# Moving half of the shared experts' work into the routing stage of a two-layer decoder

## The chip, the cores and the metric

The kernel runs on one core of a Trainium2 chip. The metric is the device time of one execution in microseconds (us). A core has five engines that run side by side and meet at semaphores: TensorE (PE in the profile) multiplies into PSUM, VectorE (DVE) and ScalarE (ACT) work on tiles, GpSimd (POOL) works on tiles in SBUF and issues indirect transfers, and SyncE (SP) issues transfers. In the kernel they are called `pe`, `dve`, `act`, `pool` and `sp`.

## What is computed

The reference is a decoder of two layers over 4 sequences of 512 tokens of width 512 (2048 tokens in all), in float32. Each layer adds three blocks to x: self-attention, cross-attention on a context, and a mixture of experts. The change touches the mixtures, the ternary weights of layer 1, and the start of layer 0's attention.

```python
# mixture, layer 1 (layer 0: 8 routed experts of 352 units in 4 groups, shared experts of 704 units)
flat = layernorm(x)
logits = flat @ router_w.T
scores = softmax(logits)
_, topk_idx = top_k(logits + router_bias, 2)
combine = renormalized scores at topk_idx, 0 elsewhere
for e in range(16):
    h = silu(flat @ Wu[e]) * (flat @ Wg[e])
    out = out + combine[:, e:e + 1] * (h @ Wd[e])
out = out + silu(flat @ Su) * (flat @ Sg) @ Sd     # shared experts: every token
x = x + out

# ternary weights of layer 1's attention, in groups of 128
scale = mean(abs(w), group); q = clip(round(w / scale), -1, 1); w_ternary = wb + (q * scale - wb)
```

## The kernel before

The kernel is a sequence of stages (`decoder`); each has its own tiles and semaphores, a program per engine, and ends with a barrier of all engines (line 117). T = 2048 tokens are NT = 16 tiles of P = 128; S = 512, D = 512, KD = D / P = 4. A product in full precision is split into high and low parts of type float32r and takes three matmuls (`three_passes`, line 87): high x high, high x low, low x high. `pipeline` (line 66) runs `step` for rising bases with a hardware loop in the middle, `unrolled` (line 81) without one; `st.live(j)` says that item base - j is in stage j, and the order of the blocks in `step` is the order on the engine's queue.

A mixture (`mixture`, line 3033) has three stages. `SharedWeights` stay in SBUF through all of them.

`route_phase` (line 2206). SP loads x, the constants and zeros for the table of slots. GpSimd loads the shared experts' weights in six pieces and splits each into high (L2353) and low (L2355). VectorE takes the statistics of x (L133, L135), then runs the norm loop over 16 tiles: the normalized tile xn (L2435), which SP stores (L2333) and TensorE transposes (L2397); ScalarE copies the high part of the transposed tile (L2377) and VectorE makes the low part (L2441). xn and the PSUM tiles have two buffers each. Behind the loop TensorE multiplies with the router's weights, four groups of 512 tokens, 12 matmuls each (L2406), VectorE copies the logits (L2476), and TensorE transposes them back (L2410). Then comes VectorE's chain of decisions, each step waiting for the one before (`then`): softmax, the two best experts, at which it lets TensorE make the rank sums (L2416, L2417), and from these (L2502 on) each token's slot (L2519), the weights (L2526) and the plan (L2536). GpSimd scatters the tokens' numbers to their slots, 32 indirect transfers (L2364). With `last_job`, which only layer 0 has, every engine then runs the ternary job before the stage ends.

`ternary_job` (line 1824) makes layer 1's ternary weights from 10 row tiles of 128x512: SP loads the rows (L1871), ScalarE casts them to bfloat16 (L1887), VectorE has ten operations (L1924 to L1942), ScalarE casts back (L1893), TensorE transposes four blocks (L1910), ScalarE copies (L1897), SP stores (L1876). Its large tiles lie in the room of x.

`expert_phase` (line 2541) gathers the routed tokens, multiplies them by their expert and stores y. The change leaves it alone.

`shared_phase` (line 2813) goes over 16 tiles with depth 3. Per tile: TensorE transposes xn (L2959), multiplies for gate and up in two halves of the units (L2934, 48 matmuls of `m.units` columns, 352 or 256), transposes h (L2945) and multiplies down (L2971, 18 or 12 matmuls of 512 columns). ScalarE makes the high parts (L2903, L2915) and the silu (L2909, L2921). VectorE makes the low parts (L2989, L3011), h (L3005, L3018), the two weighted sums of the routed results that GpSimd gathers (L2893, L2996, L2998), and the output (L3025), which SP stores (L2881).

`paired_attention_phase` (line 799) is layer 0's self-attention. Its GpSimd queue loads the values v of each unit (L899); in the first four steps `run_side_job` follows (`context_split`, line 1538): it loads 1 MB of the context (L1550), splits it into high (L1554) and low (L1556) and stores both. SP loads queries and keys (L878, L879).

## Time and profile before

| | us |
|---|---|
| median of 3 runs | 2935.07 (2931.35 to 2936.4) |
| the profiled execution | 2944.5 |
| its span, first to last instruction | 2943.0 |
| mean granted TensorE clock | 0.865 of full speed |
| TensorE busy in the span | 2256.0 (77%) |
| VectorE busy in the span | 1760.7 (60%) |

Profile times are microseconds from the span's start, unless marked ns. Stages by the timeline: layer 0's attention from 140 to 593; layer 0's routing 992 to 1169, experts to 1492, shared stage to 1711; layer 1's routing 2344 to 2488, experts to 2778, shared stage to 2943. A row of the timeline has start, duration, engine, line, operation, output<-inputs, shape and count; in brackets stands how long the engine was idle before it and what ended that. Matmuls are pipelined: one lasts longer than the distance between the starts of two.

### The profile page before, as it was taken

The numbers are of one execution on the slowest core, as the hardware profiler recorded it, in microseconds if no ns is written. First come the engines' busy times: TensorE is split into PE (matmuls) and PEld (weight loads), VectorE is DVE, ScalarE is ACT, GpSimd is POOL, SyncE is SP. The second block draws the span as 40 slices with busy tenths as digits, with TensorE's granted clock in tenths as the row PEclk, the third lists the DMA queues.
The fourth block names the chain that finished last, engine by engine and source line by source line (L and its number), as shares of the span: only waits on it lengthen the run. The fifth ranks groups of instructions, "written<-read, shape, count | busy, mean of one in ns | idle before, by whom it ended". The sixth has DMA issues, their size and how long they took to land. (4 is left out here: it accounts for less than half of the span.)

```text
span 2943.0 us, 43587 instructions
## 1 busy us (share of the span) xinstructions
PE 2256.0 (77%) x12528; PEld 1610.9 (55%) x12528; DVE 1760.7 (60%) x3183; ACT 1224.7 (42%) x1720; POOL 1176.6 (40%) x1136
## 2 busy tenths in 40 slices
PE   5669999966999231899989946699767840999899
PEld 4523333334666120788879945355455620888798
DVE  5457888626566456788833358566237461777544
ACT  2226776633333112778821123255322210888521
POOL 1244333332344423799921102122235025788611
PEclk9858999778999555899999978699888955999999
DMA  4542221137676524444333223444254231565433
GB/s 153 174 175 84 66 64 61 42 119 240 163 181 163 164 52 79 169 132 132 98 109 107 78 105 98 109 110 111 85 178 148 79 119 39 185 200 192 152 126 104
DMA packets 259875, 363.77 MB, mean 124 GB/s; under 512 B 61368, under 2 KB 142552, under 8 KB 255912
## 3 DMA queue, kind: packets, MB, share of 16 engines
q1 hardware_dynamic: 181928, 258.84, 28.1%
q0 software_dynamic: 35584, 82.46, 9.4%
q10 hardware_dynamic: 42240, 20.98, 2.4%
q8 instruction: 60, 0.98, 0.1%
q14 instruction: 63, 0.52, 0.1%
HBM read 365.03 MB, written 113.98 MB: 163 GB/s over the span
## 5 line engine op out<-in xcount | busy, mean ns | idle before, releaser
L1028 DVE TENSOR_REDUCE attn_neg_max<-attn_s_ps 128x1 f32<-128x512 f32 x512 | 323.5, 684 | 113.0 <-PE attn_s_ps L972 112.6
L935 ACT ACTIVATE attn_probs<-attn_st_ps 128x1024 f32<-128x1024 f32 x256 | 254.5, 1024 | 170.3 <-PE attn_st_ps L953 169.5
L972 PE MATMUL attn_s_ps<-attn_k_st,attn_q_st 48*128 48x512 f32 x512 | 220.5, 515 | 54.3 <-DMA attn_k_st<-kT_parts 34.5
L972 PEld LDWEIGHTS attn_s_ps<-attn_k_st,attn_q_st 48*128 48x128 f32 x512 | 99.0, 214 | 234.1 <-DVE attn_neg_max L1028 169.5
L2778 DVE TENSOR_TENSOR ffn0experts_up_lo<-ffn0experts_up_raw,ffn0experts_up_hi 128x1408 fp32r<-128x1408 f32 x80 | 189.8, 2372 | 41.0 <-ACT ffn0experts_up_hi L2674 41.0
L2667 POOL TENSOR_TENSOR ffn0experts_dn_lo<-ffn0experts_dn_raw,ffn0experts_dn_hi 128x1536 fp32r<-128x1536 f32 x40 | 186.8, 4671 | 19.1 <-ACT ffn0experts_dn_hi L2707 17.2
L2778 DVE TENSOR_TENSOR ffn1experts_up_lo<-ffn1experts_up_raw,ffn1experts_up_hi 128x1024 fp32r<-128x1024 f32 x96 | 141.7, 1477 | 87.7 <-ACT ffn1experts_up_hi L2674 87.7
L953 PE MATMUL attn_st_ps<-attn_q_st,attn_k_st 50*128 50x512 f32 x512 | 173.6, 493 | 2.8 <-DMA attn_q_st<-attn_max_lo 2.0
L1515 DVE CUSTOM_DVE_ANT_0 attn_masked<-attn_s_ps,attn_mask 128x512 f32<-128x512 f32 (+3 forms) x256 | 120.9, 490 | 80.4 <-PE attn_s_ps L1453 78.3
L406 POOL TENSOR_TENSOR qkv_q_cos<-qkv_qkv,qkv_cos 128x640 f32<-128x640 f32 x32 | 51.1, 1597 | 267.5 <-ACT qkv_qkv L353 259.9
L991 PE MATMUL attn_o_ps<-attn_probs,attn_v 128*32 128x512 f32 x1024 | 155.6, 684 | 0.3
L2667 POOL TENSOR_TENSOR ffn1experts_dn_lo<-ffn1experts_dn_raw,ffn1experts_dn_hi 128x1024 fp32r<-128x1024 f32 x48 | 136.1, 2836 | 40.1 <-ACT ffn1experts_dn_hi L2707 40.1
L1423 ACT ACTIVATE attn_probs<-attn_st_ps 128x1024 f32<-128x1024 f32 (+3 forms) x128 | 89.7, 708 | 119.2 <-PE attn_st_ps L1440 118.4
L2674 ACT ACTIVATE ffn1experts_up_hi<-ffn1experts_up_raw 128x1024 fp32r<-128x1024 f32 x96 | 101.4, 1057 | 85.4 <-DMA ffn1experts_up_raw<-in_w_up 85.4
L1395 POOL TENSOR_SCALAR_AFFINE_SELECT attn_probs<-attn_probs 128x256 f32<-128x256 f32 x128 | 52.0, 406 | 173.7 <-ACT attn_probs L1423 173.5
L1224 PE MATMUL cross_o_ps<-cross_probs,cross_v 128*128 128x512 f32 x256 | 120.3, 592 | 0.0
L2674 ACT ACTIVATE ffn0experts_up_hi<-ffn0experts_up_raw 128x1408 fp32r<-128x1408 f32 x80 | 110.2, 1378 | 16.4 <-DMA ffn0experts_up_raw<-in_w_up 16.4
L1453 PE MATMUL attn_s_ps<-attn_k_st,attn_q_st 96*128 96x512 f32 (+3 forms) x256 | 102.4, 410 | 18.9 <-DMA attn_v<-v 13.8
L1269 DVE TENSOR_REDUCE cross_neg_max<-cross_s_ps 128x1 f32<-128x512 f32 x128 | 82.2, 678 | 46.4 <-PE cross_s_ps L1208 46.3
L1176 ACT ACTIVATE cross_probs<-cross_st_ps 128x1024 f32<-128x1024 f32 x64 | 65.5, 1024 | 99.5 <-PE cross_st_ps L1193 99.5
L1453 PEld LDWEIGHTS attn_s_ps<-attn_k_st,attn_q_st 96*128 96x128 f32 x256 | 52.4, 206 | 85.1 <-DVE attn_top L1515 54.0
L899 POOL DMA_DIRECT2D attn_v<-v x32 | 25.3, 791 | 176.6 <-PE attn_o_ps L991 115.9
(516 smaller groups left out, 7022.0 us busy)
## 6 DMA issues: line engine op xcount, KB each, us to landing
ffn0experts_up_raw<-in_w_up SPq DMA_DIRECT2D x40, 1408.0 KB
ffn1experts_up_raw<-in_w_up SPq DMA_DIRECT2D x48, 1024.0 KB
ffn0experts_dn_raw<-in_w_down SPq DMA_DIRECT2D x40, 768.0 KB
ffn1experts_dn_raw<-in_w_down SPq DMA_DIRECT2D x48, 512.0 KB
qT_parts<-qkv_qT_hi ACTq DMA_DIRECT2D x48, 256.0 KB
attn_q_st<-qT_parts SPq DMA_DIRECT2D x128, 96.0 KB
attn_q_st<-qT_parts SPq DMA_DIRECT2D x48, 256.0 KB, 3.6
ffn_y<-ffn1experts_y SPq DMA_DIRECT2D x48, 256.0 KB, 3.4
```

The costliest lines, as they stand in the source:

```text
L935: act.activation(probs[g][:, :, :], st_ps[g % 2][:, :, :], ACT.Exp, scale=scale).then_inc(exp_ready, 1)
L953: mm = pe.matmul(st_ps[g % 2][:, r, :], k_st[p][half, kc * P:(kc + 1) * P], q_st[p][half, hp, :], start=True, stop=True)
L972: pe.matmul(s1_ps[BANK[g]][:, :], q_st[p][half, hp, qt * P:(qt + 1) * P], k_st[p][half, :], start=True, stop=True).then_inc(s1_ready, 1)
L991: mm = pe.matmul(o_ps[32 * h:32 * h + 32, :], v[p][:, kc, :], probs[2 * kc + h // 2][:, h % 2, :], start=kc == 0, stop=kc == KC - 1)
L1028: dve.tensor_reduce(neg_max[p % 2][:, col:col + 1], s1_ps[BANK[g]][:, :], AX.X, ALU.max, negate=True).then_inc(s1_read, 1)
L1224: mm = pe.matmul(o_ps[:, :], v[p][:, kc, :], probs[2 * st.slot(stage, 2) + g][:, b, :], start=kc == 0, stop=kc == KC - 1)
L1423: act.activation(probs[g][:, :, q0:S], st_ps[g % 2][:, :, q0:S], ACT.Exp, scale=scale).then_inc(exp_ready, 1)
L1453: pe.matmul(s1_ps[at % 2][:, 0:keys], q_st[p][0:ROWS, h, qt * P:(qt + 1) * P], k_st[p][0:ROWS, 0:keys], start=True, stop=True).then_inc(s1 ...
L1515: dve.tensor_tensor_reduce(masked[k % 2][:, 0:keys], s1_ps[place(t, n) % 2][:, 0:keys], mask[:, S - keys:S], 1.0, 3.0 * NEG, ALU.add, ALU. ...
L2667: pool.tensor_tensor(dn_lo[p][:, :, :], dn_raw[p][:, :, :], dn_hi[p][:, :, :].bitcast(F32), ALU.subtract).then_inc(dn_lo_ready, 1)
L2674: act.activation(hi[:, chunks, :], raw[:, chunks, :], ACT.Copy).then_inc(up_hi_ready, 1)
L2778: dve.tensor_tensor(lo[:, chunks, :], raw[:, chunks, :], hi[:, chunks, :].bitcast(F32), ALU.subtract).then_inc(up_lo_ready, 1)
```

## The change

**Shared experts of eight tiles in the routing stage.** `EARLY = 8`. The norm loop takes tiles 8 to 15 first and then 0 to 7 (`tile_of`), so that the transposed tiles left in SBUF are 0 to 7. The router's blocks stand in TensorE's loop behind transposes 5, 9 and 13 and behind the loop. Behind the logits' transposes TensorE works on chunks: a chunk is up to 128 of the shared units for 512 tokens (`NCH` = 6 in layer 0, 4 in layer 1; two groups of tokens). The weights are the stationary operand, so h comes out transposed and needs no transposes. The rank sums stand behind chunk 2. The product of chunks 0 to 3 and their low parts are GpSimd's, ahead of its scatters; the rest are VectorE's, behind its decisions. The hidden parts lie in the room of x. The output, x plus the shared experts' result, goes to `x_early` in DRAM.

```diff
+    CHUNKS = [(k, c * P, min(P, U - c * P)) for k in range(2) for c in range(m.chunks)]
+    NCH = len(CHUNKS)
+    NALL = GE * NCH
+    ON_POOL = 4
+    RANKS_AFTER = 2
+    DOWN_AFTER = {min(NCH * (g + 1) + 1, NALL - 1): g for g in range(GE)}
...
         @block.sync
+            for t in range(2):
+                sp.dma_start(x_again[t][:, :], x_in[t * P:(t + 1) * P, :]).then_inc(x_again_in[t], 16)
...
+            for t in range(EARLY):
+                sp.wait_ge(out_ready, t + 1)
+                sp.dma_start(x_early[t * P:(t + 1) * P, :], out[t % 2][:, :]).then_inc(early_stored[t % 2], 16)
+                if t + 2 < EARLY:
+                    sp.dma_start(x_again[t % 2][:, :], x_in[(t + 2) * P:(t + 3) * P, :]).then_inc(x_again_in[t % 2], 16)
...
         @block.gpsimd
+            for i in range(ON_POOL):
+                if i > 0:
+                    low_part(pool, i - 1)
+                multiply(pool, i)
+            low_part(pool, ON_POOL - 1)
             pool.wait_ge(filled, 16)
             pool.wait_ge(slots_ready, 1)
...
         @block.scalar
+            for i in range(NALL):
+                n, p = rows_of(i), i % 2
+                act.wait_ge(gate_ready, i + 1)
+                if i >= 2:
+                    act.wait_ge(h_ready, i - 1)
+                act.activation(silu[p][0:n, :], gate_ps[0:n, :], ACT.Silu).then_inc(silu_ready, 1)
+                if i > 0:
+                    high_part(i - 1)
+                act.wait_ge(up_ps_ready, i + 1)
+                act.activation(up[p][0:n, :], up_ps[0:n, :], ACT.Copy).then_inc(up_ready, 1)
+            high_part(NALL - 1)
...
         @block.tensor
+                if n >= NTB and n % NTB == 1:
+                    router(n // NTB - 1)
+            router(TG - 1)
...
+            for i in range(NALL):
+                shared_up(i)
+                if i == RANKS_AFTER:
+                    pe.wait_ge(ones_set, 1)
+                    pe.wait_ge(chosen_ready, 1)
+                    pe.matmul(pre_ps, before[:, :], chosen[:, :, :], start=True, stop=True)
+                    pe.matmul(tot_ps, all_ones[:, :], chosen[:, :, :], start=True, stop=True).then_inc(ranks_ready, 1)
+                if i in DOWN_AFTER:
+                    g = DOWN_AFTER[i]
+                    for t in range(NTB * g, NTB * (g + 1)):
+                        shared_down(t)
...
         @block.vector
+            for i in range(ON_POOL, NALL):
+                if i > ON_POOL:
+                    low_part(dve, i - 1)
+                multiply(dve, i)
+                if i == NALL - 1:
+                    low_part(dve, i)
+                if i in DOWN_AFTER:
+                    g = DOWN_AFTER[i]
+                    for t in range(NTB * g, NTB * (g + 1)):
+                        early_out(t)
```

`shared_up` is 12 matmuls for gate and 12 for up (one PSUM tile each), `shared_down` 18 or 12. `multiply` is h = silu x up, `high_part` and `low_part` split it, `early_out` adds x, loaded again.

**The shared stage** goes over the eight tiles 8 to 15 and finishes one early tile in each step: its x and the two routed results are loaded and summed on VectorE (`finish_early`, two operations). The loops are unrolled.

**The ternary job** moves from layer 0's routing stage to its shared stage. In step s SP loads row tile s + 1, ScalarE casts tile s + 1, VectorE works on tile s, TensorE transposes tile s - 2 and ScalarE copies tile s - 3, in the PSUM tile of x's transposes; two steps more than the stage has drain it.

```diff
         @block.sync
+                    if t >= 2:
+                        sp.wait_ge(early_step, t - 1)
+                    sp.dma_start(early_x[t % 2][:, :], x_early[t * P:(t + 1) * P, :]).then_inc(early_loaded[t % 2], 16)
+                if job and st.base == 0:
+                    job.start_sync(sp)
+                if job:
+                    job.load_next(sp, st.base)
+                if st.live(1):
+                    t = st.item(1)
+                    sp.wait_ge(early_ready, t + 1)
+                    sp.dma_start(x_out[t * P:(t + 1) * P, :], early_out[t % 2][:, :]).then_inc(early_stored[t % 2], 16)
...
         @block.tensor
+                if job:
+                    if st.live(1):
+                        pe.wait_ge(xT_lo_ready, st.item(1) + 1)
+                    job.tensor(pe, st.base)
...
         @block.vector
                     dve.tensor_tensor(out[p][:, :], y_ps[:, :], part[1][:, :], ALU.add).then_inc(out_ready, 1)
+                if st.live(1):
+                    finish_early(st.item(1))
+                if job:
+                    job.vector(dve, st.base)
```

**Attention's first values.** GpSimd loads v of the first four units ahead of step 0, instead of one in each of the first four steps.

```diff
+            for t in range(NS):
+                load_values(t, t)
             def step(st):
-                if st.live(0):
+                if st.live(0) and st.reused(0):
```

## Rows read from the trace of the kernel before

**Rows 1.** stretches of layer 0: us, busy us by engine, PEclk, DMA
```profile
992.00:1169.00 177.00, 44.68 (x172) 25.23 (x172) 107.30 (x253) 30.32 (x50) 63.93 (x52) 0.54 0.43 104
...
1492.00:1711.00 219.00, 209.06 (x1216) 195.25 (x1216) 77.04 (x114) 37.44 (x64) 30.48 (x32) 0.98 0.28 96
```

**Rows 2.** timeline, how the two routing stages end (start us, us, engine, line)
```profile
1163.23 1.12 PE L1910 MATMUL ffn0route_ternary_ps<-ffn0route_ternary_ident,ffn0route_x 128*128 128x128 f32 x4 [3.85 <-ACT ffn0route_x L1893]
...
1168.70 0.26 SPq L2608 DMA_DIRECT2D ffn0experts_plan<-ffn_plan  x1
...
2477.54 0.97 POOL L2364 DMA_INDIRECT ffn_token_of_slot<-ffn1route_token,ffn1route_slot_int  x1 [0.30 <-issue]
...
2487.57 0.23 SPq L2608 DMA_DIRECT2D ffn1experts_plan<-ffn_plan  x1
```

**Rows 3.** source line 3025: count, min/median/max ns, first and last start
```profile
L3025 DVE TENSOR_TENSOR ffn0shared_out<-ffn0shared_y_ps,ffn0shared_part x16: 691/692/693, 1522.8 to 1709.4; 128x512 f32<-128x512 f32 x16
...
L3025 DVE TENSOR_TENSOR ffn1shared_out<-ffn1shared_y_ps,ffn1shared_part x16: 691/692/692, 2803.6 to 2939.2; 128x512 f32<-128x512 f32 x16
```

**Rows 4.** timeline, outputs 13 and 15 of layer 0, 13 of layer 1
```profile
1677.33 0.69 DVE L3025 TENSOR_TENSOR ffn0shared_out<-ffn0shared_y_ps,ffn0shared_part 128x512 f32<-128x512 f32 x1 [3.62 <-PE ffn0shared_y_ps L2971]
...
1702.51 0.69 DVE L3025 TENSOR_TENSOR ffn0shared_out<-ffn0shared_y_ps,ffn0shared_part 128x512 f32<-128x512 f32 x1 [3.53 <-PE ffn0shared_y_ps L2971]
...
2916.14 0.69 DVE L3025 TENSOR_TENSOR ffn1shared_out<-ffn1shared_y_ps,ffn1shared_part 128x512 f32<-128x512 f32 x1 [2.37 <-PE ffn1shared_y_ps L2971]
```

**Rows 5.** timeline, VectorE, first and last step of one ternary tile
```profile
1115.18 0.69 DVE L1924 TENSOR_REDUCE ffn0route_ternary_sums<-ffn0route_ternary_wb 128x4 f32<-128x512 bf16 x1 [0.73 <-ACT ffn0route_ternary_wb L1887]
...
1119.62 0.42 DVE L1942 TENSOR_TENSOR ffn0route_ternary_tern<-ffn0route_ternary_wb,ffn0route_ternary_rest 128x512 bf16<-128x512 bf16 x1
```

**Rows 6.** timeline, 512-column matmuls: 14 starts apart, and next to each other
```profile
1698.20 0.39 PE L2971 MATMUL ffn0shared_y_ps<-ffn0shared_w_dn_hi,ffn0shared_hT_hi 128*128 128x512 f32 x1
...
1701.40 0.39 PE L2971 MATMUL ffn0shared_y_ps<-ffn0shared_w_dn_hi,ffn0shared_hT_lo 128*128 128x512 f32 x1
...
1054.40 0.63 PE L2406 MATMUL ffn0route_y_ps<-ffn0route_xT_lo,ffn0route_r_hi 128*8 128x512 f32 x1
...
1054.83 0.63 PE L2406 MATMUL ffn0route_y_ps<-ffn0route_xT_hi,ffn0route_r_lo 128*8 128x512 f32 x1
```

**Rows 7.** timeline, last of the norm loop, and transposes of logits
```profile
1053.18 0.69 DVE L2441 TENSOR_TENSOR ffn0route_xT_lo<-ffn0route_y_ps,ffn0route_xT_hi 128x512 fp32r<-128x512 f32 x1 [0.30 <-ACT ffn0route_xT_hi L2377]
...
1068.32 1.15 PE L2410 MATMUL ffn0route_y_ps<-ffn0route_ident,ffn0route_logT 8*128 8x8 f32 x16 [0.77 <-DVE ffn0route_logT L2476]
...
2416.17 1.18 PE L2410 MATMUL ffn1route_y_ps<-ffn1route_ident,ffn1route_logT 16*128 16x16 f32 x16 [0.77 <-DVE ffn1route_logT L2476]
```

**Rows 8.** stretches at the end of the norm loop, layer 0
```profile
1045.00:1050.00 5.00, 3.23 (x12) 2.04 (x12) 3.56 (x6) 1.75 (x3) 0.00 (x0) 0.50 0.42 157
...
1055.00:1060.00 5.00, 5.00 (x16) 1.54 (x14) 0.68 (x1) 0.00 (x0) 0.00 (x0) 0.60 0.01 3
```

**Rows 9.** timeline, VectorE, from the rank sums to the slots, layer 1
```profile
2428.78 0.07 DVE L2502 MEMSET ffn1route_base<- 128x16 f32 x1 [0.80 <-PE ffn1route_tot_ps L2417]
...
2436.90 0.18 DVE L2519 TENSOR_SCALAR ffn1route_slot_int<-ffn1route_slot_two 128x32 int32<-128x32 f32 x1
```

**Rows 10.** timeline, a weight load during the scatters and its reader
```profile
1118.09 0.63 SPq L1871 DMA_DIRECT2D ffn0route_x<-in_w_rows  x1
...
1129.50 0.63 ACT L1887 ACTIVATE ffn0route_ternary_wb<-ffn0route_x 128x512 bf16<-128x512 f32 x1 [4.72 <-DMA ffn0route_x<-in_w_rows]
```

**Rows 11.** timeline, GpSimd and VectorE in the norm loop
```profile
1031.14 3.48 POOL L2355 TENSOR_TENSOR ffn0shared_w_dn_lo<-ffn0route_w_raw,ffn0shared_w_dn_hi 128x1536 fp32r<-128x1536 f32 x1
...
1031.87 3.04 DVE L2435 TENSOR_SCALAR ffn0route_xn<-ffn0route_x,ffn0route_mean_var,ffn0route_rstd 128x512 f32 x1
```

**Rows 12.** who waited for whom, TensorE, start of attention
```profile
PE attn_s_ps L972 <- DMA attn_k_st<-kT_parts: 33.1, 3, 23.8
```

**Rows 13.** stretch in attention
```profile
225.00:230.00 5.00, 5.00 (x24) 1.66 (x16) 2.79 (x5) 2.75 (x4) 0.00 (x0) 0.50 0.93 371
```

More of the change, by code:

```diff
@@ L10 @@
+from collections import namedtuple
 from contextlib import ExitStack
@@ L1900, in on_tensor @@
-        def on_tensor(pe):
-            pe.wait_ge(consts_in, 16)
-            def step(st):
-                if st.live(1):
-                    t, p = st.item(1), st.slot(1)
-                    pe.wait_ge(tern_f_ready, t + 1)
-                    if not st.first(1):
-                        pe.wait_ge(tT_ready, t)
-                    for g in range(G):
-                        mm = pe.transpose(t_ps[:, g, :], tern_f[p][:, g, :], ident[:, :])
-                    mm.then_inc(t_ps_ready, 1)
-            pipeline(pe, n_rows, 2, step)
@@ L2180, in _ @@
             pipeline(dve, NT, 4, step)
+EARLY = 8
 class Experts:
@@ new lines, in shared_down @@
+            def shared_down(t):
+                g = t // NTB
+                cols = slice(t % NTB * P, t % NTB * P + P)
+                if t % NTB == 0:
+                    pe.wait_ge(h_lo_ready, NCH * (g + 1))
+                    pe.wait_ge(w_split, 2 * len(pieces))
+                if t >= 4:
+                    pe.wait_ge(out_ready, t - 3)
+                todo = []
+                for c, (k, c0, n) in enumerate(CHUNKS):
+                    i = NCH * g + c
+                    todo += [(u[0:n, cols], w[0:n, k, c0 // P, :])
+                             for u, w in three_passes(hT_hi(i), hT_lo(i), shared.dn_hi, shared.dn_lo)]
+                for q, (u, w) in enumerate(todo):
+                    mm = pe.matmul(y_ps[t % 4][:, :], u, w, start=q == 0, stop=q == len(todo) - 1)
+                mm.then_inc(down_ready, 1)
@@ L2859, in shared_phase @@
         out_ready = sem("out_ready")
+        job = last_job(ph, sb("ternary_space", [P, 8, D]), x_ps) if last_job else None
         block = ph.ctx.enter_context(nc.Block())
         DEPTH = 3
+        MORE = range(LATE + DEPTH, job.steps) if job else range(0)
         @block.sync
@@ L2897, in step @@
             def step(st):
+                if job and st.base == 0:
+                    job.start_scalar(act)
+                if job:
+                    job.copy_back(act, st.base)
                 if st.live(3):
@@ L2921, in step @@
                     act.activation(silu[1][:, :], gate_ps[1][:, 0:U], ACT.Silu).then_inc(silu_ready, 1)
-            pipeline(act, NT, DEPTH, step, 4)
+                if job:
+                    job.scalar(act, st.base)
+            unrolled(act, LATE, DEPTH, step, 4)
+            for s in MORE:
+                job.copy_back(act, s)
+                job.scalar(act, s)
         @block.tensor
@@ L2972, in step @@
                     mm.then_inc(down_ready, 1)
-            pipeline(pe, NT, DEPTH, step, 4)
+                if job:
+                    if st.live(1):
+                        pe.wait_ge(xT_lo_ready, st.item(1) + 1)
+                    job.tensor(pe, st.base)
+            unrolled(pe, LATE, DEPTH, step, 4)
+            for s in MORE:
+                job.tensor(pe, s)
         @block.vector
@@ L3025, in step @@
                     dve.tensor_tensor(out[p][:, :], y_ps[:, :], part[1][:, :], ALU.add).then_inc(out_ready, 1)
-            pipeline(dve, NT, DEPTH, step, 4)
+                if st.live(1):
+                    finish_early(st.item(1))
+                if job:
+                    job.vector(dve, st.base)
+            unrolled(dve, LATE, DEPTH, step, 4)
+            for s in MORE:
+                job.vector(dve, s)
 MIX0 = Experts(8, 352)
```

414 lines of the change are left out of this document (266 added, 148 removed).

## The prediction

> **What bounds the kernel now.** I read the stretches first, then the timelines of the routing stages' ends, then the outputs of the shared stages, and last the waits.
>
> In layer 0's routing stage TensorE has 44.7 us of work in 177; in the shared stage it has 209 in 219, at clock 0.98 [rows 1]. The shared stages are bound by TensorE, the routing stages by something else. Layer 0's ends with the ternary job: last transposes over at 1164.35, next stage's first transfer at 1168.70, 4.35 later. Layer 1's ends with the 32 scatters that GpSimd issues: last one over at 2478.5, next stage at 2487.57, 9.1 later [rows 2]. Half of the shared work moves from a full TensorE to an almost empty one, so the question is how far each routing stage grows.
>
> **Shared stage, layer 0.** Sixteen outputs start from 1522.8 to 1709.4 [rows 3]. The 13th starts at 1677.33, so a steady step is 154.5/12 = 12.87 us; the last two come after 12.4 and 6.9 [rows 4]. Eight tiles remain. Each step gains four transposes on TensorE, some 0.4 us (an estimate from ten that fit beside the matmuls in 12.87). Cover for the rest: a ternary tile takes VectorE from 1115.18 to 1120.04 [rows 5], 4.9 us, and I take 5.1. Finishing an early tile is two operations of about the output's 0.7 [rows 3], 1.5 with gaps. VectorE has 77.0 us for 16 tiles [rows 1], 4.8 each: 4.8 + 5.1 + 1.5 + gaps = 11.7 of 13.3. Order matters too: after an output (0.8) VectorE does the early tile, the ternary tile and then the low part of h (1.0), for which TensorE's next down product waits: 8.4 us after the last down product ended. TensorE gets there after 0.4 + 12.87 - 18 x 0.229 = 9.1. It holds, with 0.7 to spare. In the last step TensorE has almost nothing ahead of that product: 0.8 + 5.1 + 1.0 + 4.1 + hand-overs = 11.2 instead of 6.9. Intervals: 5 x 13.3 + 12.8 + 11.2 = 90.5 for 186.6, **-96.1**.
>
> Two costs at the ends. Step 0 puts ternary tile 0 on VectorE ahead of the first low part of x. Its weight rows are issued four transfers behind the first x on SP's queue (2 us), then come cast (0.6) and 5.1; the transposes and copy that x takes now (1.9) run beside that: **+6** (0 if it hides, 11 if gathers slow the load). Tiles 8 and 9 drain behind the last output: transposes, two copies, a store, **+2**. Sum -88.1. Queues: SP issues five more transfers a step at 0.4 to 0.6 us, GpSimd four gathers instead of two, 5 us of 13.3. SP's wait for an early tile holds back loads that are needed a step later. I cost both at nothing while a transfer takes less than a step; if one took more, TensorE's transposes of x would be late.
>
> **Shared stage, layer 1.** No job; a steady step is (2916.14 - 2803.6)/12 = 9.38 [rows 3, 4], VectorE's 1.5 more fits, eight steps go: **-75.0**.
>
> **Routing stages: TensorE.** A 512-column matmul costs 3.20/14 = 0.229 us at the high clock and 0.43 at the low one [rows 6]. Layer 0 adds 12 chunks x 24 and 8 down products x 18 = 432; layer 1 adds 8 x 24 and 8 x 12 = 288: 98.7 and 65.8 us, more than the routing decisions and the scatters hide in layer 0. Add 0.7 for the rank sums, 2 for a first 5 us at the low clock, and 3 where the last down products wait for their last chunk (copy, product, high and low part, each at most 0.69 [rows 7], with hand-overs). That gives 104.4 and 71.5 from the end of the logits' transposes, B.
>
> **B itself.** It is 1069.47 and 2417.35 now, in layer 0 15.6 us after the norm loop's last low part ended at 1053.87 [rows 7]. Router blocks of 12 matmuls move into the loop: three inside, one behind. TensorE idles at least 0.5 us a tile there and gets half of it back, so an inner block costs 5.1 - 1.1 = 4.0 at the low clock or 1.6 at the high one; behind the loop stand one block and 2.1 for copy and transposes. All low: 12 + 5.1 + 2.1, B later by 3.6. High from the second block on: 7.2 + 2.7 + 2.1, earlier by 3.6. The loop runs at 0.50, and the clock rose only in the unbroken matmuls behind it [rows 8]: I take **+2**. The Trainium skill, page "TensorE: Matmul & The Clock Gate", section "Part 4: PE-mode transpose", says that transposes don't count as work that lifts the clock; the loop's 0.50 with 3.2 us of 5 busy agrees. By that rule alone the blocks stay low, and the sum would be 3 us worse over both layers.
>
> Layer 0: 1069.5 + 2 + 104.4 = 1175.9 against 1164.35: **+11.6**; the end behind it stays 4.4 (output and store for copy and store). Layer 1: 2490.9 + 4.4 = 2495.3 by TensorE.
>
> **Routing stages: GpSimd.** Ahead of the scatters its queue now has four products and four low parts. The last stands behind gate block 4: 2 + 96 x 0.229 + 0.7 + 2.7 + 2.8 = 30.2 us after B. The rank sums stand behind three chunks, 19 us after B, and VectorE waits for them; the slots follow 8.3 later [rows 9], at 27.5, so GpSimd's queue is last. From slots to the last scatter's end it is 41.4 us [rows 2, 9]. The stage ends at 30.2 + 41 + 9.1 = 80.3 after the new B, 2499.7: **+12.1**. In layer 0 the same gives 1152, hidden. Outputs of early tiles go through two buffers, store and reload: during scatters a weight load issued at 1118.09 had its reader start at 1129.50, 11 us later [rows 10], against 2.7 us between down products in layer 1. That could bring TensorE's path there to 2501. I take **+12.5** for layer 1.
>
> **GpSimd against VectorE.** Beside a GpSimd tensor operation of 3.48 us a VectorE operation of the norm loop took 3.04 and ended just behind it [rows 11]. The change puts eight GpSimd operations of 1.2 (a third of that one, by size) beside VectorE's decisions: at least 0, at most five behind the rank sums, 6.0, of which 2.7 are free. The Trainium skill, page "GPSIMD Engine Reference", section "8. Key points", says that GpSimd shares its SBUF interfaces with VectorE and contends with instructions in a two-port mode or with two SBUF inputs; most of that chain has two. By that rule each would be held and the sum would be 3.3 us worse. I take 0, as the chain waits for TensorE most of that time.
>
> **Attention.** TensorE's one long wait is for keys, 33.1 us in 3 [rows 12]; none names v. Four small loads first put the context load 2.3 us later, into the first keys' loads. Between -2 and +3: **+1**.
>
> **Sum.** -88.1 - 75.0 + 11.6 + 12.5 + 1 = -138.0. The profiled execution is 2944.5 (span 2943.0), 9.4 above the median of the runs, 2935.07. So 2806.5 for it, and 2797 for the median.
>
> **Rivals.**
> - VectorE bounds layer 0's steps. For: 0.7 us to spare. Against: the sum of durations. At 15 us a step, 7 x 1.7: 2809. Chance 0.10.
> - GpSimd holds VectorE, or all router blocks run low, or both: 2800 to 2812, 2806 as one. Chance 0.13.
> - The clock is high in the loop: 5.6 x 2 earlier: 2786. Chance 0.10.
> - The change doesn't do what it says: chunks from 4 on need VectorE, free only 33 us after B (19 for the rank sums, 14 for the rest, from 2428.78 on), so TensorE stands idle beside the decisions. Up to 10 us a layer: 2817. Against: chunk 4's copy is ready at 31. Chance 0.02.
> - TensorE stays at 1.2 GHz for the added work. For: in attention it was busy 5.00 of 5 us at 0.50 [rows 13]. Against: the blocks behind the loop did lift it [rows 8]. In routing, 720 x 0.2 less 4 counted, less 5 hidden behind the scatters, plus 3: +138, 2935, no change. If ternary transposes and their waits keep it low in the eight steps too, each costs 10 more: 3015, **slower**. It decides once about 700 matmuls' worth is lost. Chance 0.03, 0.02 of it slower.
>
> **Numbers.** Forecast 0.62. The bounds in it (B 5.6 down and 1.6 up in each layer, the start 6 down and 5 up, attention 3 down and 2 up) give 2780 to 2807, not all at once 2783 to 2806; with the first two rivals 2781 to 2822. A measurement tells about 0.2% (6 us) from no change. Faster 0.97, same 0.01, slower 0.02.
>
> **What would show it.** Eight outputs a layer, 13.3 and 9.4 us apart; rank sums some 19 us after the logits' transposes, first scatter at 30; next stages near 1181 and 2500; clock 1.00 in the chunks. Steps of 15 us, or routing stages grown by over 20, would prove me wrong.

## The result and the profile after

The changed kernel took 2776.5 us (median of 4, 2771.01 to 2790.17), the kernel before 2933.21 beside it: 157 us less by the medians. The ratio with its interval is 0.9473 (0.9433 to 0.9513), 155 us less. The forecast was 138 less, 2797, in a range whose low end of 2781 lies above this median. Two later measurements of the same kernel gave 0.9511 (0.9483 to 0.9538) and 0.9501 (0.9475 to 0.9526). The mean of the three ratios is 0.9495, 148 us less; the executions spread over 2771 to 2795.

I cut the profiled executions at the same places. A stage begins with its first transfer; "logits" is VectorE's copy of them just behind their last transposes, the forecast's B; attention goes from the first score matmul to the last copied output. The first three rows hold none of the moved work, and the forecast put nothing on the first and the third.

```
us                                   before   changed (three profiles)   change forecast   measured (mean)
start to layer 0's attention          157.0    161.5   162.0   163.2          0                +5.2
attention of layer 0                  445.0    415.0   432.5   421.0         +1               -22.2
to the first normalised tile          416.5    419.4   416.0   416.8          0                +0.9
layer 0: first tile to logits          51.0     48.1    44.9    47.8         +2                -4.1
         logits to next stage          99.2    109.3   110.7   109.3         +9.6             +10.6
         to the first shared output   354.1    360.2   357.6   362.3         +6                +5.9
         shared outputs               186.6     91.4    91.4    92.0        -96.1             -95.0
to layer 1's first normalised tile    661.1    663.8   664.1   667.3         +2                +4.0
layer 1: first tile to logits          46.9     41.1    41.4    40.0         +2                -6.1
         logits to next stage          70.2     83.7    84.2    84.0        +10.5             +13.8
         to the first shared output   316.0    311.9   324.0   312.7          0                +0.2
         shared outputs               135.6     60.7    60.7    60.6        -75.0             -74.9
```

Without the first three rows the change is -145.6 us; attention's 22 us are looked into below. The profiled execution of before, with 445 us of attention, was 11 us above the median and longer than any of the timed ones; that is why the rows sum to more (-162) than the ratio gives.

The shared stages, source line 3252 of the changed kernel (count, shortest/median/longest ns, first and last start; the answer to [rows 3]):

```profile
L3252 DVE TENSOR_TENSOR ffn0shared_out<-ffn0shared_y_ps,ffn0shared_part x8: 690/692/692, 1513.5 to 1604.9; 128x512 f32<-128x512 f32 x8
...
L3252 DVE TENSOR_TENSOR ffn1shared_out<-ffn1shared_y_ps,ffn1shared_part x8: 691/692/692, 2705.3 to 2766.0; 128x512 f32<-128x512 f32 x8
```

Eight outputs a layer, from 1513.5 to 1604.9 and from 2705.3 to 2766.0. The timeline of VectorE at the end of layer 0's (answers to [rows 4]):

```profile
1579.91 0.69 DVE L3252 TENSOR_TENSOR ffn0shared_out<-ffn0shared_y_ps,ffn0shared_part 128x512 f32<-128x512 f32 x1 [2.60 <-PE ffn0shared_y_ps L3179]
...
1592.75 0.69 DVE L3252 TENSOR_TENSOR ffn0shared_out<-ffn0shared_y_ps,ffn0shared_part 128x512 f32<-128x512 f32 x1 [2.75 <-PE ffn0shared_y_ps L3179]
...
1604.91 0.69 DVE L3252 TENSOR_TENSOR ffn0shared_out<-ffn0shared_y_ps,ffn0shared_part 128x512 f32<-128x512 f32 x1 [4.38 <-PE ffn0shared_y_ps L3179]
```

Five steps are 13.29 apart (66.44 from the first, at 1513.47, to the one at 1579.91), the last two 12.84 and 12.16. Forecast: 13.3, 12.8, 11.2.

The timeline of the logits' last transposes, TensorE, then of the first transfer behind each routing stage, SP's queue (answers to [rows 7] and [rows 2]):

```profile
1042.85 1.15 PE L2515 MATMUL ffn0route_back_ps<-ffn0route_ident,ffn0route_logT 8*128 8x8 f32 x16 [0.77 <-DVE ffn0route_logT L2574]
...
2308.63 1.17 PE L2515 MATMUL ffn1route_back_ps<-ffn1route_ident,ffn1route_logT 16*128 16x16 f32 x16 [0.77 <-DVE ffn1route_logT L2574]
```

```profile
1153.25 0.24 SPq L2770 DMA_DIRECT2D ffn0experts_plan<-ffn_plan  x1
...
2393.48 0.23 SPq L2770 DMA_DIRECT2D ffn1experts_plan<-ffn_plan  x1
```

From 1044.0 to 1153.25 are 109.2 us, from 2309.8 to 2393.48 are 83.7.

The norm loop of layer 0, timeline of TensorE: four transposes early in the loop, matmuls of the second router block, four transposes behind it.

```profile
1012.34 1.11 PE L2506 MATMUL ffn0route_x_ps<-ffn0route_ident,ffn0route_xn 128*128 128x128 f32 x4 [2.45 <-DVE ffn0route_xn L2582]
...
1024.24 0.63 PE L2498 MATMUL ffn0route_log_ps<-ffn0route_xT_hi,ffn0route_r_lo 128*8 128x512 f32 x1
...
1024.66 0.63 PE L2498 MATMUL ffn0route_log_ps<-ffn0route_xT_hi,ffn0route_r_hi 128*8 128x512 f32 x1
...
1025.60 0.40 PE L2498 MATMUL ffn0route_log_ps<-ffn0route_xT_hi,ffn0route_r_hi 128*8 128x512 f32 x1
...
1025.83 0.40 PE L2498 MATMUL ffn0route_log_ps<-ffn0route_xT_lo,ffn0route_r_hi 128*8 128x512 f32 x1
...
1031.10 0.66 PE L2506 MATMUL ffn0route_x_ps<-ffn0route_ident,ffn0route_xn 128*128 128x128 f32 x4 [0.40 <-DVE ffn0route_xn L2582]
```

The block's matmuls start 0.43 apart at 1024.2 and 0.23 apart at 1025.6: inside the loop the clock went from its low level (1.2 GHz) to its high one (2.4 GHz). It fell once more, during the third block, and was back at that block's end; in the second profile it stayed up from the second block on, and the logits came at 44.9 us instead of the 48.1 and 47.8 of the two in which it fell. Four transposes in a row took 1.11 us ahead of the rise and 0.66 behind it. In before, the loop stayed at 0.50 [rows 8].

### The profile page after: what moved, and what is told of

Read it like the earlier page. It is cut to its first block and busy times, and to the rows that moved or that the text cites. A ratio compares the mean times of both kernels' runs of the same rounds, so it can differ in the third digit from the quotient of the medians.

```text
span 2769.9 us, 41856 instructions
## 1 busy us (share of the span) xinstructions
PE 2202.3 (80%) x12096; PEld 1559.5 (56%) x12096; DVE 1749.4 (63%) x3143; ACT 1224.0 (44%) x1716; POOL 1208.2 (44%) x1152
## 5 line engine op out<-in xcount | busy, mean ns | idle before, releaser
L977 PE MATMUL attn_s_ps<-attn_k_st,attn_q_st 48*128 48x512 f32 x512 | 206.4, 484 | 54.8 <-DMA attn_k_st<-kT_parts 33.6
L977 PEld LDWEIGHTS attn_s_ps<-attn_k_st,attn_q_st 48*128 48x128 f32 x512 | 91.2, 197 | 222.9 <-DVE attn_neg_max L1033 174.8
L1520 DVE CUSTOM_DVE_ANT_0 attn_masked<-attn_s_ps,attn_mask 128x512 f32<-128x512 f32 (+3 forms) x256 | 120.9, 490 | 80.3 <-PE attn_s_ps L1458 78.1
L958 PE MATMUL attn_st_ps<-attn_q_st,attn_k_st 50*128 50x512 f32 x512 | 159.8, 457 | 1.8 <-DMA attn_q_st<-attn_max_lo 0.8
L996 PE MATMUL attn_o_ps<-attn_probs,attn_v 128*32 128x512 f32 x1024 | 140.6, 622 | 0.3
L2836 ACT ACTIVATE ffn1experts_up_hi<-ffn1experts_up_raw 128x1024 fp32r<-128x1024 f32 x96 | 101.5, 1057 | 40.7 <-DMA ffn1experts_up_raw<-in_w_up 40.7
L1458 PE MATMUL attn_s_ps<-attn_k_st,attn_q_st 96*128 96x512 f32 (+3 forms) x256 | 102.4, 410 | 18.9 <-DMA attn_v<-v 13.8
L1458 PEld LDWEIGHTS attn_s_ps<-attn_k_st,attn_q_st 96*128 96x128 f32 x256 | 52.3, 206 | 84.9 <-DVE attn_top L1520 53.8
```

What stands on the lines that cost most here:

```text
L958: mm = pe.matmul(st_ps[g % 2][:, r, :], k_st[p][half, kc * P:(kc + 1) * P], q_st[p][half, hp, :], start=True, stop=True)
L977: pe.matmul(s1_ps[BANK[g]][:, :], q_st[p][half, hp, qt * P:(qt + 1) * P], k_st[p][half, :], start=True, stop=True).then_inc(s1_ready, 1)
L996: mm = pe.matmul(o_ps[32 * h:32 * h + 32, :], v[p][:, kc, :], probs[2 * kc + h // 2][:, h % 2, :], start=kc == 0, stop=kc == KC - 1)
L1458: pe.matmul(s1_ps[at % 2][:, 0:keys], q_st[p][0:ROWS, h, qt * P:(qt + 1) * P], k_st[p][0:ROWS, 0:keys], start=True, stop=True).then_inc(s1 ...
L1520: dve.tensor_tensor_reduce(masked[k % 2][:, 0:keys], s1_ps[place(t, n) % 2][:, 0:keys], mask[:, S - keys:S], 1.0, 3.0 * NEG, ALU.add, ALU. ...
L2836: act.activation(hi[:, chunks, :], raw[:, chunks, :], ACT.Copy).then_inc(up_hi_ready, 1)
```

## The experiments

All were measured beside the kernel before. Where an expectation counts a stage's end as 113, 85 or 87 us behind the logits, it counts to the next stage's first read of its plan, 3.3 to 3.6 us behind the first transfer that I use here.

### Attention's part by itself, and the change without it

```diff
             pool.memset(ones[:, :], 1.0).then_inc(ones_set, 1)
+            for t in range(NS):
+                load_values(t, t)
...
-                if st.live(0):
+                if st.live(0) and st.reused(0):
```

> The kernel before with the four early loads of values as its only change. Theory A (the prediction's): the loads move the start of attention by -2 to +3 us, no more, and the 22.6 us by which the changed kernel reached the normalised x of layer 0's routing sooner in the one profile came from the clock granted in that execution. Then this kernel takes the time of before, 2933 us, within 6 us, and its attention is shorter or longer with the clock of the execution that happens to be profiled. Rival B: values in place early keep TensorE's clock high through attention. Then about 2912 us, with attention near 415 us long in the profile instead of 445.

Measured: 2930.24 us (12 executions) beside 2928.18 (17), 1.0006 (0.9988 to 1.0025). Attention took 415.7 us in its profile, as short as in the changed kernel's first, and yet the time can't be told from that of before.

> The changed kernel with attention's loads of values put back in their old place. Theory A: no difference from the changed kernel, 2776 us within 6. Rival B: the part is worth 20 us, so 2797 us.

Measured: 2788.5 us, 0.953 (0.9511 to 0.955), between the two values expected; attention 425.3. It overlaps with the changed kernel's own later 0.9511 and 0.9501. By itself it settles nothing; with the 12 executions above, the part is worth between -3.5 and +7 us, and the 22 us of the table are not its doing. Nor are the 5 us of the table's first row: without the early loads attention also started at 162.5 to 163.6 (in this run and in the two below that write the loop of the kernel before out), and 157.0 is the exception.

What the 22 us are, two profiles of the same changed kernel show. One stretch of attention (from, to, length, busy us of PE, PEld, DVE, ACT, POOL, the granted clock, DMA share, GB/s), in the first:

```profile
305.00:340.00 35.00, 32.42 (x193) 12.31 (x195) 30.69 (x54) 25.28 (x27) 12.88 (x25) 1.00 0.21 66
```

and in the second:

```profile
305.00:340.00 35.00, 33.49 (x158) 12.39 (x150) 24.12 (x42) 19.37 (x22) 11.79 (x23) 0.71 0.16 47
```

At 1.00 TensorE does 193 matmuls in 35 us, at 0.71 158. Over the 14 profiles of this study attention took 413.7 to 445.0 us, in the four of them whose routing stages hold no shared experts 445.0, 415.7, 426.7 and 426.0. The length goes with the clock: its mean from 160 to 580 us was 0.84 in the profile with 445.0, 0.90 in those with 426, and 0.93 in those with 415.7 and 413.7. Why the clock falls in one execution and not in the next, these runs don't tell.

### Four buffers for the early outputs

```diff
-        x_again = [sb(f"x_again{p}", [P, D]) for p in range(2)]
-        out = [sb(f"out{p}", [P, D]) for p in range(2)]
+        x_again = [sb(f"x_again{p}", [P, D]) for p in range(4)]
+        out = [sb(f"out{p}", [P, D]) for p in range(4)]
```

and so for their semaphores, transfers and waits.

> The changed kernel with four buffers instead of two for the reloaded x and for the outputs of the early tiles. Theory: in layer 1 the last outputs waited 4.6 and 3.1 us for x to be loaded again, and the stage ended 3.8 us behind what the scatters need; with four buffers no output waits for a load, and layer 1's stage is 3 to 4 us shorter, layer 0's (where these loads landed in time for the second four) the same. Total -3.5, 2773 us. Rival: the store of the last output, itself slow beside the scatters, sets the end, and less than 1 us is won.

It rests on these rows of the changed kernel's timeline, SP's issue of the last but one reload and VectorE's last two early outputs:

```profile
2375.26 0.43 SPq L2420 DMA_DIRECT2D ffn1route_x_again<-x  x1
...
2382.13 0.69 DVE L2689 TENSOR_TENSOR ffn1route_out<-ffn1route_log_ps,ffn1route_x_again 128x512 f32<-128x512 f32 x1 [4.55 <-DMA ffn1route_x_again<-x]
...
2385.97 0.69 DVE L2689 TENSOR_TENSOR ffn1route_out<-ffn1route_log_ps,ffn1route_x_again 128x512 f32<-128x512 f32 x1 [3.14 <-DMA ffn1route_x_again<-x]
```

The reload issued at 2375.26 let its output start at 2382.13, 6.9 us later, while scatters were under way. The last scatter ended at 2380.6; 9.1 us behind it [rows 2] would have been 2389.7, and the stage ended at 2393.48. Measured with four buffers: 81.6 us from logits to next stage instead of 84.0, so 2.4 instead of the 3 to 4 expected, and layer 0's unchanged at 109.3. But the scatters began 30.8 us behind the logits in this profile, and 29.3, 29.2 and 30.8 in those of the changed kernel. Counted from the end of the last scatter, the stage ended after 9.4 us instead of 12.8, 13.6 and 11.7, 3.3 sooner in the mean, and no output waited for a load in its last stretch. The whole, 2783.0 us or 0.9504 (0.9482 to 0.9526), can't show so little.

### The ternary job one step later

```diff
-                if job:
-                    job.vector(dve, st.base)
+                if job and st.base >= LAG:
+                    job.vector(dve, st.base - LAG)
```

and so for every part of the job, with LAG = 1.

> The changed kernel with the ternary job one step later in the shared stage, so that the first low part of x no longer stands behind ternary tile 0 on VectorE. Theory: the 9.9 us for which TensorE waits for that low part shrink to 2, so the first output of layer 0's shared stage comes 8 us sooner; the outputs stay 13.3 apart; behind the last output one ternary tile more drains, 6 to 11 us. Total between -3 and +4, 2776 us. Rival: the tile hidden behind the wait was not what held the low part (the x of the first tile lands late), and the first output moves by less than 2 us; then the total is 6 to 11 us slower.

Who waited for whom (us in total, times, longest), TensorE, start of layer 0's shared stage, in the changed kernel:

```profile
PE ffn0shared_gate_ps L3140 <- DVE ffn0shared_xT_lo L3238: 9.9, 1, 9.9
```

and one step later:

```profile
PE ffn0shared_gate_ps L3141 <- DVE ffn0shared_xT_lo L3239: 4.6, 1, 4.6
```

The wait fell by 5.3 us and the first output came 6.0 sooner than in the mean of the changed kernel's three profiles; behind the last output it took 3 to 7 us more until layer 1's attention (173.9 for 166.6, 168.6 and 170.9). Measured 2771.5 us, 0.9477 (0.9454 to 0.95): no difference that can be told from the changed kernel. So ternary tile 0 ahead of the first low part is the forecast's +6, and moving it only moves it to the other end.

### The changed kernel again

> The changed kernel itself, once more. Theory: its true gain is the forecast's 138 us plus the 11 to 15 us by which the logits' transposes came sooner than forecast in both layers, 150 us, so 2778 us beside a kernel before of 2928; the profile shows 44 to 48 us from the first normalised tile to the logits in layer 0 and 40 to 43 in layer 1, whatever clock attention gets. Rival: the first measurement's 157 us was the clock of its executions, and a repeat gives 138 us, 2790 us, with those stretches at 51 and 47 us.

Measured: 2786.42 us, 0.9511 (0.9483 to 0.9538), 143 us. The logits came at 44.9 and 41.4 us, as in theory; the total lies nearer to the rival's. In this profile attention and layer 1's experts, which the change leaves alone, took 17.5 and 12 us more than in the first.

### Router blocks in pairs

```diff
-                if n == NTB + 1:
+                if n == 2 * NTB:
                     pe.wait_ge(r_ready, 2)
-                if n >= NTB and n % NTB == 1:
-                    router(n // NTB - 1)
-            router(TG - 1)
+                    router(0)
+                    router(1)
+            router(2)
+            router(3)
```

> The changed kernel with the router's four blocks no longer spread: two together behind tile 8 of the norm loop, two behind the loop. Theory: what brought the logits' transposes forward is that the blocks stood in TensorE's idle time of the loop, three of them hidden or half hidden. With two behind the loop, 12 more matmuls of 0.23 us stand there, 2.8 us, and the double block in the loop holds it 5 to 8 us against 5 for three single ones: 48 to 52 us from the first normalised tile to the logits in layer 0 instead of 44 to 48, as much later in layer 1; total +6 to +12. Rival: it was the clock that the blocks lifted; a double block of 24 unbroken matmuls lifts it at least as well, and the logits come no later: 44 to 48, total 0.

Measured: 46.7 us to the logits in layer 0 and 40.7 in layer 1, inside the changed kernel's 44.9 to 48.1 and 40.0 to 41.4; 2781.3 us, 0.9488 (0.9455 to 0.9521). My theory, that the place of the blocks in idle time is what counts, fell. That fits the rival, the clock, which the double block lifted too: its matmuls start 0.43 and then 0.23 apart, it took 7.0 us, and behind it four transposes took 0.66 us. The tiles of the loop then followed one another a little faster: two tiles in 2.66 us (1027.63 to 1030.29) instead of 2.98 (1014.44 to 1017.42), 0.16 a tile.

### The kernel before with the router's blocks in the loop

In the kernel before, three blocks go into the norm loop, and its turns are written out:

```diff
+                    if t >= 4 and t % 4 == 1:
+                        router(t // 4 - 1)
-            pipeline(pe, NT, 2, transposes)
+            unrolled(pe, NT, 2, transposes)
+            router(TG - 1)
```

> The kernel before, with the router's four blocks of 12 matmuls spread as in the changed kernel (three in the norm loop, one behind it) and the loop's turns written out; no shared experts in the routing stage. Theory: this alone brings the logits' transposes forward, as in the changed kernel: 44 to 48 us from the first normalised tile to the logits in layer 0 instead of 51, 40 to 43 in layer 1 instead of 47. Layer 0's stage ends with the ternary job, which starts beside it, so its stage gains less, 0 to 6; layer 1's gains all. Total -6 to -12, about 2919 us beside 2928. Rival: the logits come sooner in the changed kernel for another reason (the written-out loop, the order of its tiles), and here they come at 53 us or later in layer 0, by the forecast's +2.

and the kernel before with `unrolled` for `pipeline` in this loop alone, on all engines:

> The kernel before with the norm loop's turns written out on all engines and nothing else. Theory: a turn of the loop costs little, so the logits come at 50 to 51 us after the first normalised tile in layer 0 and at 46 to 47 in layer 1, as before, and the total is 2928 within 3. Rival: the turns' own cost is what the changed kernel saved: 45 and 41 us, total -10.

Measured: with the blocks 2918.17 us (12 executions) beside 2926.53, 0.9963 (0.9945 to 0.9981), logits at 45.6 and 40.7 us; with the loop written out alone 0.9987 (0.9967 to 1.0007), logits at 49.7 and 44.6. Before they came at 51.0 and 46.9 (52.3 and 46.8 in the profile with attention's part). A stretch in the second half of the loop, with the blocks:

```profile
1030.00:1040.00 10.00, 6.95 (x39) 3.96 (x40) 7.39 (x14) 3.41 (x6) 0.00 (x0) 1.00 0.39 144
```

and without:

```profile
1030.00:1040.00 10.00, 6.98 (x26) 4.77 (x27) 7.13 (x14) 3.76 (x7) 0.00 (x0) 0.50 0.44 165
```

TensorE is as busy in both. With transposes alone the clock is 0.50, with router blocks among them 1.00. The cuts are ten microseconds in the second half of both loops, not the same tiles. By these profiles writing the loop out brings 1.3 to 2.6 us a layer, which the forecast had not counted, and the blocks another 4.1 and 3.9. The first of the two is uncertain: its whole is no change that can be told, the changed kernel's own loop differs by 3.2 us between profiles in layer 0, and of layer 1's 2.3 only 1.1 lie in the loop; the rest lies behind it, where the code is the same and the clock rose sooner. The order of the tiles, which this kernel doesn't change, isn't needed for the gain.

### Four early tiles instead of eight

```diff
-EARLY = 8
+EARLY = 4
```

with the transposed tiles' room left at eight. Layer 1 then has four chunks in all, of which GpSimd gets three.

> The changed kernel with four instead of eight tiles of the shared experts in the routing stage. Theory: the routing stage hides the first four whole behind decisions and scatters, and only the second four lengthen it. So layer 0's stage ends 79 to 80 us after the logits instead of 113 minus nothing else (30 us less), layer 1's at 79 to 83 instead of 87; the shared stages take four steps more, 13.3 each in layer 0 and 9.4 in layer 1. Sum -30 - 5 + 53 + 37.5 = +55, about 2833 us. Rival: TensorE is the bound from the first tile on, so that four tiles less take 52 us off layer 0's stage and 33 off layer 1's; then the total is within 6 us of the changed kernel's.

The transfers that open the next stage and the copies of the logits, by tile (shortest/median/longest ns, first and last start):

```profile
L2771 SPq DMA_DIRECT2D ffn0experts_plan<-ffn_plan x1: 242/242/242, 1125.5 to 1125.5; - x1
...
L2624 DVE COPY ffn0route_logits<-ffn0route_back_ps x1: 292/292/292, 1046.5 to 1046.5; 128x128 f32<-128x128 f32 x1
...
L2771 SPq DMA_DIRECT2D ffn1experts_plan<-ffn_plan x1: 236/236/236, 2405.7 to 2405.7; - x1
...
L2624 DVE COPY ffn1route_logits<-ffn1route_back_ps x1: 424/424/424, 2326.9 to 2326.9; 128x256 f32<-128x256 f32 x1
```

79.0 us from logits to next stage in layer 0 and 78.8 in layer 1, both at the scatters' pace; with eight tiles it is 109.3 and 83.7. Four tiles less take 30 us off layer 0's stage and 5 off layer 1's.

The first four tiles aren't free either. In layer 1 the kernel before needs 70.2 us, 8.6 less. By tile, layer 1's scatters (count, ns, first and last start), before and here:

```profile
L2364 POOL DMA_INDIRECT ffn_token_of_slot<-ffn1route_token,ffn1route_slot_int x32: 963/967/1091, 2437.9 to 2477.5; - x32
```

```profile
L2451 POOL DMA_INDIRECT ffn_token_of_slot<-ffn1route_token,ffn1route_slot_int x32: 963/967/1069, 2356.2 to 2395.8; - x32
```

They last as long, 39.6 us, but the first comes 29.3 us behind the logits instead of 20.5: the rank sums stand behind three chunks and let VectorE go on 19.6 us behind the logits instead of 11.4 [rows 9], while it waits 7.8 us for them. TensorE's work on four tiles is hidden behind decisions and scatters; its place ahead of the rank sums puts both 8 to 9 us later.

The shared stages grew by 47.3 (53 expected; the 12 outputs outlast the ternary job, and the last interval is 6.9 again) and 37.4. Measured 2822.6 us, 0.9628 (0.9593 to 0.9664), 36 to 40 us above the changed kernel's repeats, where these rows sum to 49. The intervals, about 10 us to each side here and 7 to 8 in the repeats, leave room for the difference; the rival's 6 us are excluded.

### A better version

```diff
-    ON_POOL = 4
-    RANKS_AFTER = 2
+    ON_POOL = 4 if grouped else 3
+    RANKS_AFTER = 2 if grouped else 1
```

on top of the four buffers; only layer 0 is `grouped`.

> The changed kernel with the four buffers of the run before and, in layer 1 alone, the rank sums behind chunk 1 instead of 2 and three chunks' products on GpSimd instead of four. Theory: layer 1's slots come 4 us sooner and GpSimd is free for them, so the first scatter comes 24 to 25 us after the logits' transposes instead of 29 to 31, and the stage ends 77 to 80 us after them instead of 87; 7 to 9 us less in layer 1, nothing in layer 0, about 2770 us where the changed kernel takes 2778. Rival: TensorE stands waiting for the chosen experts at the earlier place, or for the fourth chunk's product on VectorE, and loses what the scatters win: then the first scatter is sooner but the stage ends within 2 us of 85.

Its timeline, layer 1 (logits at 2306.6): first scatter, last early output, next stage.

```profile
2331.77 1.06 POOL L2451 DMA_INDIRECT ffn_token_of_slot<-ffn1route_token,ffn1route_slot_int  x1 [0.17 <-issue]
...
2380.67 0.69 DVE L2690 TENSOR_TENSOR ffn1route_out<-ffn1route_log_ps,ffn1route_x_again 128x512 f32<-128x512 f32 x1 [2.03 <-PE ffn1route_log_ps L2549]
...
2384.61 0.23 SPq L2771 DMA_DIRECT2D ffn1experts_plan<-ffn_plan  x1
```

The first scatter comes 25.2 us behind the logits, the stage ends after 78.0, 3.9 behind the start of the last output: TensorE bounds it now. Measured 2771.5 us, 0.9471 (0.9443 to 0.95), 15 us under the changed kernel beside it. Both were then repeated.

> The kernel with four buffers and sooner rank sums in layer 1, once more. Theory: its layer 1 stage ends 81 to 82 us behind the logits against 87 to 89 in the changed kernel, 6 to 7 us less, 0.2% of the whole, and the 15 us by which its median stood under that of the changed kernel in the run before were half clock; so 6 us less than the changed kernel beside it. Rival: the 15 us repeat, and something outside the routing stage pays.

> The changed kernel a third time, beside the run above. Theory: 0.948 to 0.951 of the kernel before, between its two earlier ratios; from the first normalised tile to the logits 44 to 48 us in layer 0 and 40 to 43 in layer 1, attention anywhere between 414 and 433 us. Rival: one of the two earlier ratios (0.947 or 0.951) was an outlier and this one repeats the other within 0.001.

Measured: 2777.22 and 2782.6 us, 0.9489 (0.9464 to 0.9514) and 0.9501 (0.9475 to 0.9526). The stage repeated to 0.1 us: 78.1 against 84.0. The totals differ by 5 us this time. The version is better by the 6 us of its stage; that the whole is faster the intervals don't show, as they overlap.

## Why the prediction was wrong

The direction, the place of the bounds and the large terms held. One small step, B, was off by 14 us. In part by luck, as smaller errors went the other way, the mean of the three ratios still makes 2787 us of the 2935.07, inside the range. The first median lies 4.5 us below it because it also came out 6 to 10 us lower than the two later ones, and that part is the spread of the executions.

**B itself, the step that failed.** Forecast: the logits' transposes 2 us later in each layer, at best 3.6 sooner. Measured: 2.9 to 6.1 sooner in layer 0, 5.5 to 6.9 in layer 1: 14 us over both layers, more than the 10 by which the forecast missed the mean of three. Against it, the other changed rows came out 7.6 dearer together, 3.3 of them in layer 1's routing stage. What failed was the choice of the low clock for the blocks: from [rows 8] I took it that only unbroken matmuls lift the clock; blocks of 12 between transposes did. The working's own high case, 3.6 us sooner, is close to what the blocks brought when they were added alone, 4.1 and 3.9. Second, I gave the written-out turns no price; the profiles put them at 1.3 to 2.6 us a layer, with the doubts above. Third, and least, I counted the high clock for the blocks' matmuls alone, not for the transposes of the loop: at 0.16 us a tile that is about 1 us a layer at most, an estimate from the run with the double block. The rival "the clock is high in the loop" was what happened, with a chance of 0.10 and 5.6 us a layer, where 6.1 and 8.1 were measured against the forecast's +2.

**The rule on transposes.** The loop with transposes alone stayed at 0.50 although TensorE was busy for 6.98 of 10 us. The Trainium skill, page "TensorE: Matmul & The Clock Gate", section "Part 4: PE-mode transpose", says that transposes don't count as work that lifts the clock; the trace agrees. What I drew from it, that the blocks beside them stay low, doesn't follow, and the runs with blocks show 1.00.

**Shared stage, layer 0.** Right: -95.0 for -96.1. The last interval was 12.2 instead of 11.2. The fill was +5.9 for +6, and the run with the job one step later shows its cause to be the one named. The drain was +1.5 for +2: from the last output to layer 1's attention 168.7 us in the mean for 167.2; the other 2.5 of that row lie in stages that the change leaves alone.

**Shared stage, layer 1.** Right: -74.9 for -75.0.

**Routing, TensorE's path.** Right: B + 109.3, 110.7 and 109.3 for 108.8. The version with four tiles shows where this path begins to bound: there both stages go at the scatters' pace, and the second four add 30 us in layer 0.

**Routing, GpSimd's path.** In layer 1 rank sums came 18.1 us behind the logits (19), slots 27.4 (27.5), the first scatter 29.3 (30.2). The timeline of VectorE and GpSimd, changed kernel:

```profile
2327.88 0.07 DVE L2647 MEMSET ffn1route_base<- 128x16 f32 x1 [4.35 <-PE ffn1route_rank_ps L2557]
...
2337.24 0.18 DVE L2664 TENSOR_SCALAR ffn1route_slot_int<-ffn1route_slot_two 128x32 int32<-128x32 f32 x1
...
2337.39 1.51 POOL L2397 TENSOR_TENSOR ffn1route_x<-ffn1route_h,ffn1route_x 128x512 fp32r<-128x512 f32 x1 [2.04 <-ACT ffn1route_x L2473]
...
2339.06 1.06 POOL L2450 DMA_INDIRECT ffn_token_of_slot<-ffn1route_token,ffn1route_slot_int  x1 [0.17 <-issue]
```

The queue of GpSimd, its last low part at 2337.39, is last, as said. But the stage ended after 83.7 us, not 80.3: the reload and store of early outputs beside the scatters, which I had put at 2501 at most, 81.7 behind the new B, and then counted for 0.4 us. This term was too small by 3.3, and its bound too low as well; four buffers gave it back (3.3 from the last scatter on, 2.4 from the logits on). Of the 13.8 us by which this stage grew, 9 are the later start of the scatters, which the forecast had right.

**GpSimd against VectorE.** I took 0. Layer 1 of the changed kernel, timeline of both engines:

```profile
2331.76 1.29 POOL L2397 TENSOR_TENSOR ffn1route_x<-ffn1route_h,ffn1route_x 128x512 fp32r<-128x512 f32 x1 [2.89 <-ACT ffn1route_x L2473]
...
2331.93 0.42 DVE L2654 TENSOR_REDUCE ffn1route_tiles_of<-ffn1route_over 128x16 f32<-128x256 f32 x1
...
2332.39 0.94 DVE L2655 TENSOR_TENSOR ffn1route_pairs<-ffn1route_lower,ffn1route_tiles_of 128x256 f32<-128x256 f32 x1
```

GpSimd works from 2331.76 to 2333.05. VectorE's reduction beside it took 0.42 us; the tensor operation that follows took 0.94 instead of the 0.42 that it has in before, and ended just behind GpSimd's. In layer 0 six operations of the decisions were held so, each by about 1 us. From rank sums to slots it came to +1.9 us in layer 0 (8.5 for 6.6) and +1.2 in layer 1 (9.4 for 8.1 [rows 9]), covered by TensorE in layer 0 and by GpSimd's own queue in layer 1. The Trainium skill, page "GPSIMD Engine Reference", section "8. Key points", says that GpSimd contends with instructions that use a two-port mode or have two SBUF inputs; all six, and the one above, have two SBUF inputs, the reduction has one. The trace agrees. The 0 in the sum held because the delay was covered, not because there was none. A run without GpSimd's products was not made.

**Attention.** Right, as far as the runs can tell: nothing (1.0006, -3.5 to +7 us). TensorE's long wait for keys stayed, 33.6 us for 33.1.

**The rivals.** VectorE didn't bound layer 0's steps (13.29), the chunks didn't wait for it, and TensorE did not stay low: it ran the chunks at 0.23 us a matmul.

**The range.** Its low end rested on B's bound, 5.6 us a layer below the forecast. With the 8 that were measured in layer 1, taken for both layers, its full width would have begun at 2775 and held all three medians; the second and third, 2786 and 2783, lie in it as it stands.

## What to carry to other kernels

Moving work from a stage that TensorE bounds into one that it doesn't is priced by what the receiving stage hides: here TensorE's work on the first four tiles was hidden, and the next four cost 30 us in one layer and 5 in the other. Price also what the work stands ahead of: the rank sums behind three chunks put the scatters 9 us later in layer 1, and moving them one chunk forward was part of what made the better version 6 us faster there. When matmuls are spread among transposes, price the clock for everything around them too, and look in the diff for loops that were written out. Cut profiled executions at fixed places before comparing: stretches that the change doesn't touch differed by up to 30 us with the clock, more than the effects in question.

## What the runs showed of the hardware

- The granted clock of an untouched stage changes from execution to execution: attention took 414 to 445 us in 14 profiles, with the same matmuls, at a mean clock of 0.93 in the short ones and 0.84 in the longest.
- A transfer of 256 KB that was issued during GpSimd's scatters needed 6.9 us until its reader started; in layer 0, with the scatters over, no output of the second four waited for one.
- In the second half of the norm loop, with TensorE busy for 7 of 10 us in both, the granted clock was 0.50 with transposes alone and 1.00 with router blocks among them.
- Six VectorE operations with two inputs in SBUF took about 1 us longer each beside a GpSimd operation of 1.3 us.
